# One zero fill instead of sixteen, and query transfers moved into the loop

**Profile.** One profiled execution on the slowest core, in us unless ns is written; L12 is line 12 of the kernel. 1 busy time (PEld: TensorE's weight loads), 2 busy tenths in 40 slices (PEclk: granted clock), 3 DMA queues, 4 the chain that ended last, 5 costly groups with the idle time before them and its releaser, 6 DMA issues. The chain is left out here.

```text
span 1190.3 us, 23522 instructions
## 1 busy us (share of the span) xinstructions
PE 901.3 (76%) x7667; PEld 710.5 (60%) x7667; DVE 655.3 (55%) x1537; ACT 523.7 (44%) x1089; POOL 342.9 (29%) x355
## 2 busy tenths in 40 slices
PE   4687877887866578459999997477785798989970
PEld 2355655555645468459877775367773566666650
DVE  7655545555452878556433332375863555555548
ACT  4544534444443166322333322255663566666650
POOL 3723131313110025780000000576661222222220
PEclk9678988989796758769999999698897899999995
DMA  6932222222210235540122221487410000000002
GB/s 144 202 70 71 65 67 66 63 68 60 61 41 23 65 114 177 178 151 27 46 63 68 68 64 54 129 213 205 118 56 1 0 0 1 0 1 0 0 1 62
DMA packets 79577, 85.19 MB, mean 72 GB/s; under 512 B 17622, under 2 KB 70022, under 8 KB 79494
## 3 DMA queue, kind: packets, MB, share of 16 engines
q1 hardware_dynamic: 69158, 67.55, 20.1%
q0 software_dynamic: 7296, 14.71, 5.0%
q10 hardware_dynamic: 3040, 1.81, 0.6%
HBM read 52.90 MB, written 16.25 MB: 58 GB/s over the span
## 5 line engine op out<-in xcount | busy, mean ns | idle before, releaser
L633 DVE TENSOR_REDUCE a_mx<-ps 112x2 f32<-112x750 f32 x128 | 119.7, 935 | 53.4 <-PE ps L331 49.9
L525 ACT ACTIVATE a_Pf<-ps 125x672 f32<-125x672 f32 x128 | 91.2, 729 | 68.5 <-PE ps L279 67.6
L1970 POOL TENSOR_TENSOR f_rl<-f_rf,f_rh 128x448 bf16<-128x448 f32 x64 | 66.2, 1035 | 186.6 <-DVE f_rh L1998 186.6
L51 PE MATMUL ps<-f_w2hi,f_hh 128*128 (+1 forms) x292 | 84.9, 291 | 39.1 <-DVE f_hl L1325 39.1
L279 PE MATMUL ps<-a_stkQ,a_stkK 98*125 98x224 bf16 (+1 forms) x384 | 67.4, 290 | 49.9 <-DMA a_stkQ<-a_cneg 49.9
L1478 POOL DMA_INDIRECT a_yg<-f_yd,pos x32 | 33.5, 1048 | 213.5 <-POOLq L88 205.1
L1323 DVE CAST f_hh<-f_hf 128x512 bf16<-128x512 f32 (+1 forms) x57 | 32.6, 571 | 109.5 <-ACT f_hf L1181 85.4
L1951 ACT ACTIVATE f_rf<-ps,f_ln 128x112 f32<-128x112 f32 x256 | 91.7, 436 | 1.3 <-PE ps L1927 1.3
L279 PEld LDWEIGHTS ps<-a_stkQ,a_stkK 98*125 98x125 bf16 x384 | 52.0, 155 | 61.2 <-issue 31.1
L331 PE MATMUL ps<-a_stkK,a_stkQ 96*112 96x375 bf16 x256 | 76.4, 385 | 15.8 <-ACT a_qf L460 5.3
L51 PE MATMUL ps<-f_w2hi,f_rh 128*112 128x256 bf16 x256 | 73.2, 286 | 19.4 <-POOL f_rl L1970 19.4
(11 more groups left out here) (359 smaller groups left out, 2622.8 us busy)
## 6 DMA issues: line engine op xcount, KB each, us to landing
f_raw<-F_w SPq DMA_DIRECT2D x28, 512.0 KB, 4.1
a_ctxF<-ctxT SPq DMA_DIRECT2D x16, 375.0 KB, 5.5
a_cT<-ctxT SPq DMA_DIRECT2D x16, 375.0 KB, 6.1
a_cR<-ctx SPq DMA_DIRECT2D x16, 375.0 KB
f_xd<-a_zero SPq DMA_DIRECT2D x16, 328.0 KB
f_xg<-f_xd SPq DMA_DIRECT2D x41, 128.0 KB, 2.2
f_yd<-f_yo SPq DMA_DIRECT2D x41, 128.0 KB, 1.7
a_stkK<-a_KS SPq DMA_DIRECT2D x96, 46.9 KB, 3.1
```

The source lines that it names most:

```text
L51: ins = nc.tensor.matmul(out, l, r, start=first and i == 0, stop=last and i == len(steps) - 1)
L525: nc.scalar.activation(Pf[:, s % PB], psST[:C, s % 2, :SC, :QW], ACT.Exp).then_inc(exp_done, 1)
L633: nc.vector.reduce_max(mx[:, n.odd, 2 * j:2 * j + 2], psMX[:T, :, :S], AX).then_inc(mx_red, 1)
L1970: nc.gpsimd.tensor_tensor(rl[:, t.odd], rf[:, t.odd], rh[:, t.odd], ALU.subtract).then_inc(r_lo, 1)
```

**Timings so far.**

| | us |
|---|---|
| median of three runs | 1190.42 (1189.7 to 1190.51) |
| profiled execution, its own time | 1191.97 |
| its span | 1190.3 |
| PE busy in the span | 901.3 (76%) |
| DVE busy in the span | 655.3 (55%) |
| beginning, up to the first matmul of the maxima | 0 to 47.9 |
| loop, up to the first matmul of the output projection | 47.9 to 384.3 |

**Computes.**

```python
def _L0_xattn_ref(tgt, src, Wq, bq, Wk, bk, Wv, bv, Wo, bo):
    q = jnp.einsum('btd,hdk->bhtk', tgt, Wq) + bq[None, :, None, :]
    k = jnp.einsum('bsd,hdk->bhsk', src, Wk) + bk[None, :, None, :]
    v = jnp.einsum('bsd,hdk->bhsk', src, Wv) + bv[None, :, None, :]
    scores = jnp.einsum('bhtk,bhsk->bhts', q, k) * scale
    weights = jax.nn.softmax(scores, axis=-1)
    out = jnp.einsum('bhts,bhsk->bhtk', weights, v)
    return out.transpose(0, 2, 1, 3).reshape(B, T, H * Dh) @ Wo + bo
...
x = x + jnp.tanh(g_xattn[0]) * _L0_xattn_ref(_layernorm(x, axis=-1), ctx_1024, ...)
x = x + jnp.tanh(g_ffn[0]) * _L0_ffn_ref(_layernorm(x, axis=-1), ...)
```

**Patch.** The sixteen fills leave SyncE's queue. `zero` grows to 128 partitions, and GpSimd issues one transfer of all 41 blocks (5,248 rows of 1 KB) when it has issued its last keys; it then waits for it. The query transfers of groups 1 to 3 go to GpSimd's queue in the loop steps in which keys of rows 1, 2 and 3 are placed; group 3's masked queries get a place of their own (over `xT`). PE waits for groups 1 to 3 at the end of the step of n = 3, and ScalarE no longer waits for them. The beginning's order on PE and ScalarE changes, and the tanh moves behind the projections, with a square root first.

```diff
-        zero = sb("zero", [FILL // FILL_ROWS, D], F32)
+        zero = sb("zero", [P, D], F32)
...
+        masked = [QS[:, 0], QS[:, 1], QS[:, 0], k.xT[0][:].rearrange("p t n -> p (t n)").rearrange(
+            "p (i b t h q) -> p i b t h q", i=2, b=GB, t=KD, h=2)]
...
                     eng.dma_start(stkQ[32 * i:32 * i + 32, rows(g), :, jj, :],
-                                  QS[32 * jj:32 * jj + 32, g % QN, part].rearrange("p b t h q -> p b t (h q)"))\
+                                  masked[g][32 * jj:32 * jj + 32, part].rearrange("p b t h q -> p b t (h q)"))\
...
-                def fill(b):
-                    sp.dma_start(xd[bass.ds(b.b * FILL, FILL), :].rearrange("(p r) d -> p r d", r=FILL_ROWS),
-                                 zero[:].unsqueeze(1).broadcast_to([FILL // FILL_ROWS, FILL_ROWS, D])).then_inc(k.filled, 16)
...
-                    if b is not None:
-                        fill(b)
...
                 emit(None, None, None, ring(0), (ring(1),), (ring(2),))
-                stack_queries(sp, 2)
-                sp.wait_ge(zero_set, 1)
                 run(sp, emit)
-                sp.wait_ge(k.filled, 16 * B)
...
                 queries(1, 1)
+                turn_tokens(3)
                 keys(ring(0), 1)
-                turn_tokens(3)
+                queries(2, 0)
+                queries(2, 1)
                 pe.wait_ge(w_lo, 3)
                 vals(ring(0), 0)
-                queries(2, 0)
-                queries(2, 1)
-                vals(ring(0), 1)
                 queries(3, 0)
                 queries(3, 1)
+                vals(ring(0), 1)
...
-                    if n is not None and isinstance(n.b, int) and n.b == 2:
-                        for g in range(1, NG):
-                            pe.wait_ge(q_in[g], 3 * JJ * 16)
...
+                    if n is not None and isinstance(n.b, int) and n.b == GB - 1:
+                        for g in range(1, NG):
+                            pe.wait_ge(q_in[g], 3 * JJ * 16)
...
-                        if g >= QN:
-                            act.wait_ge(q_in[g - QN], 3 * JJ * 16)
...
+                    if g == QN:
+                        act.wait_ge(q_in[0], 3 * JJ * 16)
...
-                        for g in range(NG):
-                            act.wait_ge(q_in[g], 3 * JJ * 16)
...
+                        if isinstance(w.b, int) and 1 <= w.b < NG:
+                            stack_queries(pool, w.b)
...
-                stack_queries(pool, 1)
                 emit(None, None, None, ring(0), (ring(1),), ())
                 low(3)
-                stack_queries(pool, 3)
                 run(pool, emit)
+                pool.dma_start(xd.rearrange("(n p) d -> p n d", p=P),
+                               zero[:].unsqueeze(1).broadcast_to([P, NBLK, D])).then_inc(k.filled, 16)
+                pool.wait_ge(k.filled, 16)
```

More of the change, by code:

```diff
@@ L129, in l0_attention @@
         root = sb("root", [T, B], F32)
-        eps = sb("eps", [T, 1], F32)
+        eps, warm = sb("eps", [T, 1], F32), sb("warm", [T, 1], F32)
         stkQ = sb("stkQ", [98, B, KD, JJ, QW], BF16)
@@ L145, in l0_attention @@
         attn = k.xn
-        FILL = NBLK * P // B
-        FILL_ROWS = 8
-        zero = sb("zero", [FILL // FILL_ROWS, D], F32)
+        zero = sb("zero", [P, D], F32)
         ONES = 200
@@ L169, in l0_attention @@
         (g_in, b_in, bo_in, id_zero, id_done, eps_set, tanh_done, pair_sum, pair_done, st_done, var_done, root_done,
-         rstd_done, xn_done, x_full, x_hi, x_lo, w_hi, w_lo, wo_scaled, bo_scaled, q_full, q_copied, q_hi, q_lo) = (
+         rstd_done, xn_done, x_full, x_hi, x_lo, w_hi, w_lo, wo_scaled, bo_scaled, q_full, q_copied, q_hi, q_lo, warmed) = (
             sem(s) for s in ("gin", "bin", "boin", "idzero", "iddone", "epsset", "tanh", "pairsum", "pair", "stats", "var",
                              "root", "rstd", "xn", "xfull", "xhi", "xlo", "whi", "wlo", "woscaled", "boscaled", "qfull",
-                             "qcopied", "qhi", "qlo"))
+                             "qcopied", "qhi", "qlo", "warmed"))
         rows = lambda g: slice(GB * g, GB * (g + 1))
@@ L455, in queries, with copied @@
                         act.wait_ge(pair_done, 1)
-                    for m in range(KD):
+                    if g == QN:
+                        act.wait_ge(q_in[0], 3 * JJ * 16)
+                    def copied(m):
                         n = KD * g + m
@@ L460, in queries, with masks @@
                         nc.scalar.activation(qf[:, m], queried(n), ACT.Identity, bias=bias[:, 0, m:m + 1]).then_inc(q_copied, 1)
-                        act.wait_ge(q_copied, n + 1)
-                        if g >= QN:
-                            act.wait_ge(q_in[g - QN], 3 * JJ * 16)
+                    def masks(m):
+                        act.wait_ge(q_copied, KD * g + m + 1)
                         for h in range(2):
-                            nc.scalar.activation(QS[:, g % QN, 0, :, m, h, :], qf[:, m].rearrange("p (b q) -> p b q", q=T), ACT.Copy,
+                            nc.scalar.activation(masked[g][:, 0, :, m, h, :], qf[:, m].rearrange("p (b q) -> p b q", q=T), ACT.Copy,
                                                  scale=pair[:, h:h + 1]).then_inc(q_hi, 1)
+                    copied(0)
+                    if g == NG - 1:
+                        copied(1)
+                        masks(0)
+                    else:
+                        masks(0)
+                        copied(1)
+                    masks(1)
                 act.dma_start(raw[:, 0], a["L0_Wq"].rearrange("(t p) n -> p t n", p=P)).then_inc(wl_in[0], 16)
@@ L475, in _ @@
                 act.dma_start(bo_b[:], a["L0_bo"].partition_broadcast(T)).then_inc(bo_in, 16)
-                act.wait_ge(g_in, 32)
-                nc.scalar.activation(k.tg_x[:], k.g_x[:], ACT.Tanh).then_inc(tanh_done, 1)
-                nc.scalar.activation(k.tg_f[:], k.g_f[:], ACT.Tanh).then_inc(tanh_done, 1)
+                act.wait_ge(eps_set, 1)
+                nc.scalar.activation(warm[:], eps[:], ACT.Sqrt).then_inc(warmed, 1)
                 high(0)
                 deviation(0)
-                high(1)
                 deviation(1)
                 x_high(0)
+                high(1)
                 cast(ring(0))
-                high(2)
                 deviation(2)
                 x_high(1)
+                high(2)
                 queries(0)
@@ L492, in _ @@
                 queries(1)
+                x_high(3)
                 project(ring(0), 1)
-                x_high(3)
-                cast(ring(1))
+                queries(2)
                 act.wait_ge(v_ones, 1)
                 project(ring(0), 2)
-                queries(2)
+                cast(ring(1))
+                queries(3)
                 project(ring(0), 3)
+                act.wait_ge(g_in, 32)
+                nc.scalar.activation(k.tg_x[:], k.g_x[:], ACT.Tanh).then_inc(tanh_done, 1)
+                nc.scalar.activation(k.tg_f[:], k.g_f[:], ACT.Tanh).then_inc(tanh_done, 1)
                 act.wait_ge(wl_in[3], 16)
@@ L506, in _ @@
                 nc.scalar.activation(bo_b[:], bo_b[:], ACT.Copy, scale=k.tg_x[:T, 0:1]).then_inc(bo_scaled, 1)
-                queries(3)
                 def emit(p, b, n, w, x, l):
@@ L588, in queries @@
                 def queries(g):
-                    if g >= QN:
-                        dve.wait_ge(q_in[g - QN], 3 * JJ * 16)
+                    if g == QN:
+                        dve.wait_ge(q_in[0], 3 * JJ * 16)
                     for m in range(KD):
@@ L593, in queries @@
                             dve.wait_ge(q_hi, 2 * (KD * g + m) + h + 1)
-                            nc.vector.scalar_tensor_tensor(QS[:, g % QN, 1, :, m, h, :], qf[:, m].rearrange("p (b q) -> p b q", q=T),
-                                                           pair[:, h:h + 1], QS[:, g % QN, 0, :, m, h, :],
+                            nc.vector.scalar_tensor_tensor(masked[g][:, 1, :, m, h, :], qf[:, m].rearrange("p (b q) -> p b q", q=T),
+                                                           pair[:, h:h + 1], masked[g][:, 0, :, m, h, :],
                                                            ALU.mult, ALU.subtract).then_inc(q_lo, 1)
@@ L1023, in _ @@
                     split2(l)
-                pool.wait_ge(filled, 16 * B)
+                pool.wait_ge(filled, 16)
                 pool.wait_ge(pos_done, 1)
```

**Effect.** The kernel now needs 6.6% less time.

The changed kernel takes 1110.81 us in the median (1109.68 to 1114.34); beside it the kernel before took 1190.47 us. The ratio is 0.9337 with a 95% interval from 0.9315 to 0.9359: 79.7 us less.

A forecast was written before the change was run, and what follows sets the result against it. The prediction took the loop as bound by PE, which waits each step for the second half of the maxima. Savings of 35 + 7 + 7 + 2 = 51 us gave 1139 us, range 1115 to 1164 us.

The forecast's parts named there:

- the step on which the forecast was built: Late loop step: fill issued at 339.86, four small transfers behind it take 9.37 us to issue, PE idle 5.72 us.
- a slower outcome: One large fill also at 24 GB/s, holding the block's end until about 525 instead of 340; slower given 0.04.
- 35 us from the waits: Loop: 35 of PE's 49.9 us waiting for the maxima's second half saved, part turning into the next wait.
- 7 us from PE's slower work after a wait: Loop: three score matmuls take 0.82 us after a wait, 0.45 before; about 0.5 us a step back, 7 in all.
- 7 us at the beginning: Beginning: PE's 5.27 us wait for last queries' copies goes; with query transfers spread over three steps, 7 us saved.
- 2 us at the end (4 less 2): Output projection: 4 of 6.00 us idle go, less about 2 for the large fill beside the last maxima.
- the rival outcome: One transfer of 5.37 MB at 24 GB/s takes 224 us, kernel about 1325 us; held unlikely, slower given 0.04.
- the two terms of the loop: Loop: 35 us from PE's waits for the maxima and 7 us from PE's slow return after waits.

**Why the prediction was wrong.**

The main cause of the measured outcome is the shape of the old fill, the 328 KB of zeros that SyncE wrote to a buffer in each step of the loop. With 41 partitions such a fill ran at 24 to 25 GB/s for some 14 us of each step, and held up SyncE's transfers beside it, from SyncE's queue as from ScalarE's. With the rest of the change in place, the fills on SyncE's queue in 41 partitions gave 1201.4 us, in 82 partitions 1119.9 us, in 128 partitions 1104.4 us, and on ScalarE's queue 1194.0 us in 41 and 1103.4 us in 128. The change removed that shape; the fill alone, made one transfer of 128 partitions in the kernel before, gave 1114.4 us. That a fill of 41 partitions runs on one single DMA engine is inferred; the trace does not list the engines one by one. The rates double with 82 partitions. The mean DMA share of the sixteen engines is 0.07 to 0.08 in the last step of the loop of the kernel before and behind it, close to one in sixteen. And in the traces' records of single packets, the 1 KB packets of the fills run one at a time with 41 partitions (94% of their time in the kernel before), two at a time with 82 (83%), and with 128 sixteen at a time is the most frequent number (38% with the fills on SyncE's queue).

The Trainium skill, on the page "DMA: Bandwidth & Descriptors", section "Why a DMA increments its semaphore by 16 and not by 1", states that a transfer is split over the largest number of engines, up to 16, that divides the size of the slowest dimension on both sides: by that rule 41 gives one engine, 82 two and 128 sixteen. The runs agree: 24 to 25 GB/s and one packet at a time, then 48 to 50 GB/s and two, and with 128 partitions up to some sixteen and a landing in 2.9 us. The same page, in "Issuing engines are not separate DMA queues", says that transfers of all issuing engines run on the same 16 DMA engines. That the fill of 41 partitions is as slow on ScalarE's queue, 1194.0 us against 1187.5 before, fits this.

Point by point:

- That the old fill makes PE wait for the second half of the maxima, and that this is what the change removes: right. The wait fell from 49.9 to 2.3 us.
- That SyncE's queue is held up behind the fill: it was. A transfer of the maxima took up to 6.79 us to issue before and at most 1.35 after; in the step on which the forecast was built, the first of the four transfers alone took 6.10 of the 9.37 us. But the place in the queue is not the cause. A fill of 128 partitions in the same queue cost nothing that can be seen, and one of 41 partitions in ScalarE's queue cost as much as the old one. The forecast's remark that 128 partitions can be spread over the DMA engines better than 41 was the right one; it stood only in the argument against a slower outcome.
- 35 us from the waits, a term that was too small: the loop lost 44.8 us of PE's idle time. The forecast kept back 15 us of the 49.9 for a next wait, and hardly one came: PE's idle time in the fourteen steps fell to 11.6 us in all.
- 7 us from PE's slower work after a wait: this is the step that failed most. It was sized by three score matmuls next to one wait, 0.5 us a step. Measured are 25.2 us. After ten of the thirteen waits in the fourteen steps it was not three matmuls but all of PE's work that ran at half clock, for some 3 to 7 us (47 matmuls in the 6.48 us behind one wait, at 0.50). The clock granted in the fourteen steps was 0.91 in the mean and in the last one 0.57, and it is 1.00 in both after the change, where the longest wait for the maxima is 2.33 us instead of 5.73.
- 7 us at the beginning: 3.4, up to the first transposes of the maxima of row 1. The wait for the copies of the last queries went, but PE then waited 6.59 us for the first keys.
- 2 us at the end (4 less 2): 5.7. The wait for the last fill went, 6.00 us of idle PE becoming 0.80, and the one wait of 2.33 us beside the large fill is already in the loop's time. The large fill ran at 313 to 345 GB/s and was over 12 us before the output projection, so the rival outcome in which it crawls at 24 GB/s and the kernel takes 1325 us was far off.
- In sum 51 us were forecast, and 79.1 are found up to the output projection. The misses at the beginning (3.6 us too much) and at the end (3.7 too little) cancel by luck; the two terms of the loop, 42 us forecast and 70.0 measured, are the whole difference, 18.2 us of it from the clock and 9.8 from the waits.

**What to carry to other kernels.**

Look at the partition count of every transfer, also of those that nobody waits for: here a flat, low rate at a DMA share of about one sixteenth was the sign, and a shape of 128 partitions cured it. Moving the slow transfer to ScalarE's queue only changed what PE waited for, keys instead of maxima. When a wait in front of PE is to go, read the granted clock of the whole stretch as well; here it was worth more than half as much as the idle time itself.

**What the runs showed of the hardware.**

- A transfer slow on its own account delayed others in a queue in which it did not stand. With the fills of 41 partitions on ScalarE's queue, PE waited 73.9 us for keys; with fills of 128 partitions there, 8.9 us. SyncE's key transfers took 1.08 us to issue and 3.9 us to land in the median, against 0.60 and 2.3. GpSimd's landed in 2.4 us against 2.1.
- SyncE itself stands still over the issue beside such a fill in its own queue: up to 6.79 us for one small transfer, against 1.35 us at most without the sixteen fills.
- The length of a wait alone did not decide on PE's clock: in the kernel before it fell to half after waits of 1.96 and 2.23 us and stayed at full after waits of 2.49 and 2.81 us. In the last step it was 1.00 after a wait of 2.33 us in the changed kernel, and 0.58 after one of 2.34 us in the kernel with the fill alone changed. What else decides was not followed up.
- The dose is steep, not proportional: with the fills on SyncE's queue, halving the time of a fill by 82 partitions in place of 41 took PE's wait for the maxima from 67.1 to 8.2 us. Why it falls so far was not followed up.
- GpSimd's single transfer of 5,248 KB in rows of 1 KB landed 19.9 us after its issue, and small transfers issued beside it cost PE only 2.33 us once. Fourteen fills of 128 partitions spread over the loop, on ScalarE's queue, ended up slightly lower (0.9269, interval 0.9240 to 0.9299, against 0.9337, 0.9315 to 0.9359, in another set); why was not tried.
